# Another order of the operations within a step of a pipelined local attention, and the copy of v on ScalarE

**Trace summary.** How to read it: one execution, slowest core, us unless ns; L and a number is a source line. 1 busy time by engine, 2 the same in 40 slices (tenths; PEclk the granted TensorE clock), 3 DMA queues, 4 the chain that set the end, 5 groups by cost and what they waited for, 6 DMA issues and landing times. The chain is left out here.

```text
span 3239.7 us, 51853 instructions
## 1 busy us (share of the span) xinstructions
PE 2844.2 (88%) x18128; PEld 1358.2 (42%) x18128; DVE 2311.4 (71%) x3159; ACT 1752.4 (54%) x3590; POOL 2070.9 (64%) x1562
## 2 busy tenths in 40 slices
PE   3899889889989577777768999999999999999698
PEld 2445445444544244445532333333333333333466
DVE  5776777677666277467557777777777777777587
ACT  3556656665665256446524555555555555555487
POOL 4788888888888455335424666666666666666332
PEclk8999999999999789889878999999999999999799
DMA  4000000000000211011000000000000000000000
GB/s 86 1 1 1 1 1 1 1 1 1 1 1 1 50 24 27 24 25 26 17 16 1 1 1 1 1 1 1 1 1 1 1 1 1 1 1 1 21 20 26
DMA packets 45811, 31.55 MB, mean 10 GB/s; under 512 B 24654, under 2 KB 38528, under 8 KB 45568
## 3 DMA queue, kind: packets, MB, share of 16 engines
q1 hardware_dynamic: 45568, 28.43, 3.8%
HBM read 17.94 MB, written 1.05 MB: 6 GB/s over the span
## 5 line engine op out<-in xcount | busy, mean ns | idle before, releaser
L1588 POOL TENSOR_TENSOR at_acc_pool<-at_acc_pool,at_pT 128x512 f32<-128x512 f32 x576 | 771.3, 1339 | 381.5 <-ACT at_pT L1461 362.2
L1461 ACT ACTIVATE at_pT<-ps 128x512 f32<-128x512 f32 x1024 | 556.2, 595 | 448.8 <-PE ps L1379 448.8
L627 POOL TENSOR_TENSOR at_acc<-at_acc,at_pT 128x512 f32<-128x512 f32 (+3 forms) x512 | 626.6, 1224 | 140.2 <-ACT at_pT L400 83.4
L1493 DVE TENSOR_REDUCE at_negm<-ps 128x1 f32<-128x2048 f32 x256 | 586.7, 2292 | 139.1 <-PE ps L1360 135.2
L1388 PE MATMUL ps<-at_pT,V 128*64 128x512 f32 x2048 | 495.9, 605 | 0.7 <-ACT at_pT L1461 0.7
L400 ACT ACTIVATE at_pT<-ps 128x512 f32<-128x512 f32 (+3 forms) x640 | 307.3, 533 | 244.5 <-PE ps L241 172.9
L499 DVE TENSOR_REDUCE at_negm<-ps 128x1 f32<-128x128 f32 (+15 forms) x256 | 325.4, 1281 | 102.7 <-PE ps L276 102.5
L1378 PE MATMUL ps<-at_q_hh,k_hl 128*128 128x512 f16 x1024 | 392.3, 383 | 0.6 <-ACT at_pT L1461 0.6
L1379 PE MATMUL ps<-at_q_ml,k_uh 128*128 128x512 f16 x1024 | 389.1, 380 | 0.0
L259 PE MATMUL ps<-at_pT,at_V 128*64 128x512 f32 (+3 forms) x1280 | 282.2, 544 | 0.6 <-ACT at_pT L400 0.6
L274 PE MATMUL ps<-at_k_hh,at_q_hl 128*128 128x512 f16 (+3 forms) x640 | 160.9, 350 | 83.2 <-DVE at_negm L499 82.0
(11 more groups left out here) (251 smaller groups left out, 5757.2 us busy)
## 6 DMA issues: line engine op xcount, KB each, us to landing
loc_vs<-loc_v SPq DMA_DIRECT2D x64, 128.0 KB, 2.3
moe_w<-L_ffn_w SPq DMA_DIRECT2D x16, 256.0 KB, 3.0
loc_wqkv<-L_ffn_wqkv SPq DMA_DIRECT2D x3, 768.0 KB, 5.3
wo<-L_attn_wo SPq DMA_DIRECT2D x2, 512.0 KB, 9.2
wq<-L_attn_Wq SPq DMA_DIRECT2D x2, 512.0 KB, 5.5
WoD<-L_attn_Wo SPq DMA_DIRECT2D x2, 512.0 KB, 6.0
out<-x SPq DMA_DIRECT2D x4, 256.0 KB, 2.3
loc_h<-xf SPq DMA_DIRECT2D x8, 127.0 KB
```

Source lines behind the costliest of these rows:

```text
L627: pool.tensor_tensor(mine[:, cols], first[:, cols], pT[(s + kt) % RING][:, cols], ALU.add).then_inc(added, 1)
L1461: nc.scalar.activation(pT[kt % RING][:], ps[:, ST + kt % 2, :], ACT.Exp).then_inc(probs_ready, 1)
L1493: nc.vector.tensor_reduce(negm[u % 2][:, m:m + 1], ps[:, MX:MX + 4, :].rearrange("p b n -> p (b n)"), AX_X, ALU.max, negate=True).then_inc ...
L1588: pool.tensor_tensor(mine[:], first[:], pT[b][:], ALU.add).then_inc(added["pool"], 1)
```

**Starting point.**

| | before |
|---|---|
| time, median | 3243.6 us |
| profiled execution, its time | 3241.41 us |
| profiled execution, its span | 3239.7 us |
| TensorE (PE) busy | 2844.2 us, 88% |
| VectorE (DVE) busy | 2311.4 us, 71% |
| GpSimd (POOL) busy | 2070.9 us, 64% |
| ScalarE (ACT) busy | 1752.4 us, 54% |
| granted TensorE clock, mean | 0.954 |
| first q projection / last addition of y in the local stage | 1132.2 us / 1620.0 us |

**Task.**

```python
def shift_token(t):            # second half of the channels from the token before
...
def _layer(x, wqkv, qs, ksc, wo, lg, lb, w1, b1, w2, b2):
    h = shift_token(x)
    q, k, v = jnp.split(h @ wqkv, 3, axis=-1)
    q, k, v = (to_heads(q), to_heads(k), to_heads(v))
    q = l2norm(q) * qs
    k = l2norm(k) * ksc
    q, k = rotary_xpos(q, k)   # q*cos + rotate_half(q)*sin, scaled by position
    o = local_attention(q, k, v)   # WINDOW = 64: own window and the one before, causal, softmax
    x = x + o @ wo
    h = shift_token(x)
...
    return x + h @ w2 + b2
```

**Patch.** It reorders operations within a step, on three engines. On TensorE the q and k matmuls of tile `tau` come ahead of the transposition of tile `tau - 2`. On ScalarE the copy of q and k out of PSUM comes first in the step, the first half of the transposed probabilities is copied before the transposed q and k, and the copy of v out of its bank, which VectorE made, is now made here, between the copies of the output (`oT`) and of the next tile's transposed input (`hT`). On VectorE the cosine product (`cos_ready`) is taken one step later, for tile `tau - 1`; the addition that ends the rotation comes behind it; the maximum of the scores (`negm`) comes before the scaling of q and k; and the sum of squares and what follows it come last, behind the addition of y.

```diff
--- before.py
+++ after.py
@@ -993,6 +993,16 @@
             pe.wait_ge(cleared, 1)
             with pe.Fori(0, LAYERS) as i:
                 for tau in steps():
+                    j = tau
+                    if 0 <= j < NT:
+                        if j == 0:
+                            pe.wait_ge(w_in, i * 64 + 64)
+                        pe.wait_ge(xT_out, i * NT + j + 1)
+                        if j > 0:
+                            pe.wait_ge(raw_ready, i * NT + j)
+                        ht = hT[:, j * P:(j + 1) * P]
+                        nc.tensor.matmul(ps[:, B_Q, :], ht, wqkv[:, 0:INNER], start=True, stop=True)
+                        nc.tensor.matmul(ps[:, B_K, :], ht, wqkv[:, INNER:2 * INNER], start=True, stop=True).then_inc(qk_ready, 1)
                     j = tau - LAG_S
                     if 0 <= j < NT:
                         pe.wait_ge(qk_scaled, i * NT + j + 1)
@@ -1004,16 +1014,6 @@
                         for m in range(LH):
                             mm = nc.tensor.transpose(ps[:, B_QT + m // 4, m % 4 * P:(m % 4 + 1) * P], flat[:, m, :], const["ident"][:])
                         mm.then_inc(qkT_turned, 1)
-                    j = tau
-                    if 0 <= j < NT:
-                        if j == 0:
-                            pe.wait_ge(w_in, i * 64 + 64)
-                        pe.wait_ge(xT_out, i * NT + j + 1)
-                        if j > 0:
-                            pe.wait_ge(raw_ready, i * NT + j)
-                        ht = hT[:, j * P:(j + 1) * P]
-                        nc.tensor.matmul(ps[:, B_Q, :], ht, wqkv[:, 0:INNER], start=True, stop=True)
-                        nc.tensor.matmul(ps[:, B_K, :], ht, wqkv[:, INNER:2 * INNER], start=True, stop=True).then_inc(qk_ready, 1)
                     j = tau - LAG_O
                     if 0 <= j < NT:
                         pe.wait_ge(p_scaled, i * NT + j + 1)
@@ -1117,6 +1117,12 @@
             act.wait_ge(cleared, 1)
             with act.Fori(0, LAYERS) as i:
                 for tau in steps():
+                    j = tau
+                    if 0 <= j < NT:
+                        act.wait_ge(qk_ready, i * NT + j + 1)
+                        if j >= 2:
+                            act.wait_ge(rot_ready, i * NT + j - 1)
+                        nc.scalar.activation(raw[j % 2][:], ps[:, B_Q:B_K + 1, :].rearrange("p a (k e) -> p a k e", e=HD), ACT.Copy).then_inc(raw_ready, 1)
                     j = tau - LAG_S
                     if 0 <= j < NT:
                         act.wait_ge(qkT_turned, i * NT + j + 1)
@@ -1124,19 +1130,15 @@
                             nc.scalar.activation(kT[j % 2][:, :, 0:WIN], kT[(j - 1) % 2][:, :, P:P + WIN], ACT.Copy)
                         else:
                             nc.scalar.activation(kT[0][:, :, 0:WIN], ps[:, B_KT, :].rearrange("p (k n) -> p k n", n=P)[:, :, 0:WIN], ACT.Copy)
+                    j = tau - LAG_O
+                    if 0 <= j < NT:
+                        act.wait_ge(pT_turned, i * NT + j + 1)
+                        nc.scalar.activation(pT[j % 2][:, 0:4, :], ps[:, B_S, :].rearrange("p (k n) -> p k n", n=P), ACT.Copy).then_inc(pT_outA, 1)
+                    j = tau - LAG_S
+                    if 0 <= j < NT:
                         nc.scalar.activation(qT[j % 2][:], ps[:, B_QT, :].rearrange("p (k n) -> p k n", n=P), ACT.Copy)
                         nc.scalar.activation(kT[j % 2][:, :, WIN:WIN + P], ps[:, B_KT, :].rearrange("p (k n) -> p k n", n=P), ACT.Copy)\
                             .then_inc(qT_out, 1)
-                    j = tau - LAG_O
-                    if 0 <= j < NT:
-                        act.wait_ge(pT_turned, i * NT + j + 1)
-                        nc.scalar.activation(pT[j % 2][:, 0:4, :], ps[:, B_S, :].rearrange("p (k n) -> p k n", n=P), ACT.Copy).then_inc(pT_outA, 1)
-                    j = tau
-                    if 0 <= j < NT:
-                        act.wait_ge(qk_ready, i * NT + j + 1)
-                        if j >= 2:
-                            act.wait_ge(rot_ready, i * NT + j - 1)
-                        nc.scalar.activation(raw[j % 2][:], ps[:, B_Q:B_K + 1, :].rearrange("p a (k e) -> p a k e", e=HD), ACT.Copy).then_inc(raw_ready, 1)
                     j = tau
                     if 0 <= j < NT:
                         act.wait_ge(raw_ready, i * NT + j + 1)
@@ -1145,6 +1147,13 @@
                     if 0 <= j < NT:
                         act.wait_ge(o_ready, i * NT + j + 1)
                         nc.scalar.activation(oT[j % 2][:], ps[:, B_X, :].rearrange("p (k n) -> p k n", n=P), ACT.Copy).then_inc(o_out, 1)
+                    j = tau
+                    if 0 <= j < NT:
+                        act.wait_ge(v_ready, i * NT + j + 1)
+                        if j >= RV:
+                            act.wait_ge(o_ready, i * NT + j - RV + 1)
+                            act.wait_ge(v_shifted[(j - RV + 1) % RV], shifted(i, j - RV + 1))
+                        nc.scalar.activation(V[j % RV][:], ps[:, B_V, :], ACT.Copy).then_inc(v_out, 1)
                     j = tau + 1
                     if 0 <= j < NT:
                         act.wait_ge(xT_turned, i * NT + j + 1)
@@ -1216,15 +1225,17 @@
                         statistics(group_after(tau, 2))
                     if tau == NT + LAG_O - 2:
                         normed(0)
+                    j = tau - LAG_O
+                    if 0 <= j < NT:
+                        dve.wait_ge(pT_turned, i * NT + j + 1)
+                        nc.vector.tensor_copy(pT[j % 2][:, 4:8, :], ps[:, B_S + 1, :].rearrange("p (k n) -> p k n", n=P)).then_inc(pT_outB, 1)
                     j = tau - 1
                     if 0 <= j < NT:
-                        for ready in (cos_ready, sinA_ready, sinB_ready):
-                            dve.wait_ge(ready, i * NT + j + 1)
-                        nc.vector.tensor_tensor(qk[j % RQ][:], qk[j % RQ][:], sq[j % 2][:], ALU.add).then_inc(rot_ready, 1)
-                        dve.wait_ge(rot_ready, i * NT + j + 1)
-                        dve.wait_ge(rinv_ready, i * NT + j + 1)
-                        nc.vector.tensor_tensor(qk[j % RQ][:].rearrange("p a k e -> p (a k) e"), qk[j % RQ][:].rearrange("p a k e -> p (a k) e"),
-                                                rinv[j % 2][:].unsqueeze(2).to_broadcast([P, 2 * LH, HD]), ALU.mult).then_inc(qk_scaled, 1)
+                        w = wtab[:, :, j, :].unsqueeze(2)
+                        dve.wait_ge(raw_ready, i * NT + j + 1)
+                        if j >= RQ:
+                            dve.wait_ge(qkT_turned, i * NT + j - RQ + 1)
+                        nc.vector.tensor_tensor(qk[j % RQ][:], raw[j % 2][:], w[:, 0:4:2].to_broadcast([P, 2, LH, HD]), ALU.mult).then_inc(cos_ready, 1)
                     j = tau - LAG_S - 1
                     if 0 <= j < NT:
                         g = group_after(tau, 2)
@@ -1234,39 +1245,35 @@
                         nc.vector.reciprocal(rsum[j % 2][:], sums[j % 2][:]).then_inc(rsum_ready, 1)
                         if g is not None:
                             aggregates(g)
-                    j = tau - LAG_O
-                    if 0 <= j < NT:
-                        dve.wait_ge(pT_turned, i * NT + j + 1)
-                        nc.vector.tensor_copy(pT[j % 2][:, 4:8, :], ps[:, B_S + 1, :].rearrange("p (k n) -> p k n", n=P)).then_inc(pT_outB, 1)
-                    j = tau
-                    if 0 <= j < NT:
-                        w = wtab[:, :, j, :].unsqueeze(2)
-                        dve.wait_ge(raw_ready, i * NT + j + 1)
-                        if j >= RQ:
-                            dve.wait_ge(qkT_turned, i * NT + j - RQ + 1)
-                        nc.vector.tensor_tensor(qk[j % RQ][:], raw[j % 2][:], w[:, 0:4:2].to_broadcast([P, 2, LH, HD]), ALU.mult).then_inc(cos_ready, 1)
-                    j = tau
-                    if 0 <= j < NT:
-                        dve.wait_ge(sq_ready, i * NT + j + 1)
-                        nc.vector.tensor_reduce(ss[j % 2][:].rearrange("p (a k) -> p a k", a=2), sq[j % 2][:], AX_X, ALU.add).then_inc(ss_ready, 1)
-                        dve.wait_ge(v_ready, i * NT + j + 1)
-                        if j >= RV:
-                            dve.wait_ge(o_ready, i * NT + j - RV + 1)
-                            dve.wait_ge(v_shifted[(j - RV + 1) % RV], shifted(i, j - RV + 1))
-                        nc.vector.tensor_copy(V[j % RV][:], ps[:, B_V, :]).then_inc(v_out, 1)
-                        dve.wait_ge(ss_ready, i * NT + j + 1)
-                        nc.vector.tensor_scalar(ssc[j % 2][:], ss[j % 2][:], 1e-24, 0.0, ALU.max, ALU.add).then_inc(ssc_ready, 1)
-                        nc.vector.tensor_tensor(sq[j % 2][:, :, :, 0:half], raw[j % 2][:, :, :, half:HD],
-                                                w[:, 1:4:2, :, 0:half].to_broadcast([P, 2, LH, half]), ALU.mult).then_inc(sinA_ready, 1)
+                    j = tau - 1
```

(31 more changed lines are left out.)

**Forecast.** The prediction took a cycle of waits through TensorE's wait for y to set the local stage's 12.80 us step. Savings of 2 x (12 x 3.0 + 8 x 0.5) = 80 us gave 3164 us, range 3135 to 3200.

**Effect.** New time over old: 0.9773, so faster.

The kernel after takes 3168.55 us (median of 4 runs, 3166.17 to 3169.07) against 3242.03 us before: a ratio of 0.9773, with a 95% interval of 0.9756 to 0.979, so 73.5 us less. The profiled execution has a span of 3164.4 us (3239.7 before), and TensorE a mean granted clock of 0.966 (0.954).

The account below looks back on a forecast made before the run.

Parts of the forecast that it names:

- A cycle of waits, not engine work, sets the step: Local stage's steady state: no engine fills the 12.80 us step (VectorE busy 9.33, ScalarE 8.10, TensorE 10.05 us); waits set it.
- The cycle runs through TensorE's wait for y: Local stage: TensorE idles 2.48 us until VectorE's addition of y; the transposition, then q and k, come only after it.
- A full step falls from 12.80 us by 3.0 us, 12 such steps in each layer: 72 us: Local stage, two layers of 12 full steps: each step goes from 12.80 to 9.8 us, 3.0 us less.
- Eight partial steps a layer gain 0.5 us each: 8 us: Local stage, two layers: 8 partial steps in each gain perhaps a sixth as much as full ones, 0.5 us each.
- VectorE loses 0.68 us a step with the v copy: Local stage: without the v copy VectorE's work goes from 9.33 to 8.65 us a step; ScalarE comes to 8.7.
- Half clock becomes rarer, not counted on: TensorE, q and k matmuls: granted clock of 0.53, near 1.2 GHz, should be rarer; if it stays, a step takes about 10.3 us.
- ScalarE becomes a new cycle, 3255 us: Local stage: ScalarE's fixed order holds TensorE at half clock, steps 13.2 us, kernel about 3255 us; chance of slower 0.04.

**Why the prediction was right, and where its parts were not.**

Main cause: two cycles of waits of nearly equal length tied TensorE, ScalarE and VectorE together in every step of the local stage, and the change cuts both, so the mean full step falls from 12.2 to 9.74 us. One goes from the copy of q and k through VectorE's chain of products and sums to the maximum of the scores, the exponentials and the next copy; the other from the addition of y (the projected output) through the transposition of q and k and the matmuls queued behind it. Part of the gain is TensorE's clock, which was at half level for a part of the 13 longer ones of 22 full steps before and of none after: 13 x 1.53 = 20 us of the 53.8 that these steps gave, by an estimate from their two lengths (12.81 and 11.28 us). With TensorE's order put back alone the kernel took 3202.95 us, with VectorE's order put back alone 3202.06 us, against 3168.55 us with both. Each is needed for some 34 us of the 73.5. With the v copy put back on VectorE it took 3176.61 us, 65.7 us less than the kernel before beside it, more than the 56.5 us of the two orders alone added up (that kernel also had ScalarE's new order).

- *A cycle of waits, not engine work, sets the step.* Right. VectorE's work over the 11 full steps was 101.3 us before and 100.5 us after, while their time went from 134.8 to 107.2 us. After the change VectorE's work does set it: it is busy 8.60 of the 9.13 us of a usual step.
- *The cycle runs through TensorE's wait for y.* Half right. That wait of 2.48 us was real, but the prediction named one cycle where there were two. TensorE's new order alone brought 13.9 us; VectorE's alone 42.6 us; the v copy's move alone 34.8 us. They add to 91.3 us, more than the whole change: the cuts overlap.
- *A full step falls from 12.80 us by 3.0 us, 12 such steps in each layer: 72 us.* Mis-sized. 12.80 us was the longer of two lengths (12.81 us in 13 full steps and 11.28 us in 9, mean 12.2), and from tile 4 to tile 15 there are 11 steps. The end point, 9.8 us forecast and 9.74 measured, was close, in part by luck: it was taken between 9.3 us for VectorE's work with some waits and 10.3 us with q and k at half clock, but no full step ran at half clock, the usual one took 9.13 us, and the mean is longer for steps of 10.1 to 11.3 us in which VectorE has more to do. The starting point was the longer kind of step. These stretches gave 53.8 us.
- *Eight partial steps a layer gain 0.5 us each: 8 us.* Mis-sized the other way: 22.2 us while the pipeline fills and 0.2 us while it drains. While it fills, the copy of q and k of tile 2 no longer stands behind the transposition for tile 0: it starts 10.2 us after that of tile 0, where it was 15.0 us. Both orders are needed for this as well: filling two layers took 78.3 us before, 77.6 with TensorE's order alone, 75.7 with VectorE's alone, and 56.1 after. The two errors nearly cancel, 76 us found against 80 forecast; that the total came out within 5 us is luck.
- *VectorE loses 0.68 us a step with the v copy.* Right in kind, but only 8.1 us of time hang on it in the new order (3176.61 us with it put back). VectorE's work did not fall by 0.68 us a step, to 8.65, but came to 100.5 / 11 = 9.1 us: without the copy the clamp of the sums of squares takes 1.25 us in place of 0.16 and the sine product 0.69 in place of 1.47, and the busy time of 11 steps is lower by 2.4 us, or 0.22 a step, as much as the mean step is shorter (9.74 against 9.96 and 9.93).
- *Half clock becomes rarer, not counted on.* It went altogether from the full steps of the kernel after (granted clock 0.91 before, 1.00 after). Before, the stretch under the k matmul at 0.53, the level of 1.2 GHz, came after VectorE had kept TensorE idle for 2.5 us. The 12.8 us from 1194.5 to 1207.3, a step of the longer kind, had a mean of 0.87, and the 12.8 us behind them, which hold one of the shorter kind, 0.97; the two lengths differ by 1.53 us, so about that is what the half clock cost where it fell. The wait is not the whole condition: before the step at full clock TensorE had been idle for 2.76 us (until 1207.36), longer than before the one that fell. The Trainium skill, "TensorE: Matmul & The Clock Gate", section "HAM oscillation — how this bites in real kernels", describes a kernel whose waits between short groups of matmuls send the clock to half level over and over. The traces agree in part: the clock fell over and over where TensorE waited 2.5 to 2.8 us in nearly every step, though not in each of them; with VectorE's order alone, where about half of the waits were 1.6 us, it fell in four of 22 full steps, all behind longer ones (2.17 to 2.69 us); and in the full steps after, where the waits were under 1 us but for the first of each layer (1.8 us), it did not fall.
- *ScalarE becomes a new cycle, 3255 us.* This did not come. ScalarE is busy 90.6 of 107.2 us in the full steps after, yet the output matmuls of the usual step wait last for VectorE's copy of the transposed probabilities (done at 1195.29), not for ScalarE's (1195.06). The step is 9.13 us and not 13.2, and TensorE's clock stays at 1.00.

ScalarE's own new order was never run alone, so its share stays open. While TensorE keeps its old order, ScalarE's order and the v copy's move together bring nothing: 3202.95 us with both beside VectorE's order, 3199.65 us with VectorE's order alone.

**What to carry to other kernels.**

In a software pipeline with one in-order program for each engine, look at what each instruction stands behind as well as at what it waits for: an operation that the next step hangs on (here the maximum of the scores) belongs ahead of work that has a whole step to spare, and a matmul that has its inputs belongs ahead of one that waits. Follow every cycle once around before counting on a cut: where a second one is only a little shorter, one cut alone shows little (13.9 us here) and the second cut pays for both. Take the length of a step as a mean over many steps, and count the filling steps by themselves. Where an operation has two inputs from two engines, look which copy ends last: here VectorE's half of the probabilities, 0.23 us behind ScalarE's, ties the new step to VectorE's work.

**What the runs showed of the hardware.**

A small VectorE operation can last until a GpSimd operation that began before it ends. The clamp of 128 x 16 elements took 0.17 us where it started before GpSimd's product of 128 x 512 elements, and 0.94 us where it started 0.35 us after it, ending at 1192.47 us with that product (1192.44); in the kernel after it takes 1.25 us, from 1193.44 to 1194.69, and GpSimd's product ends at 1194.65. Which operation pays follows from the order: with the v copy put back on VectorE into the kernel after, the sine product is the one that starts behind GpSimd's, and takes 1.47 us in place of 0.69, while the clamp takes 0.16. The Trainium skill, "SBUF — State Buffer", section "SBUF: two separate sides", says that VectorE and GpSimd share one pair of ports, which whoever starts first holds for its whole instruction, where VectorE's instruction has two inputs in SBUF or runs in a mode that uses both port pairs; the ends that coincide agree with that. That the clamp runs in such a mode is not shown here. So a cut on VectorE can bring more than the operation that it removes, or less, through what the next one then overlaps. No run here put the clamp elsewhere by itself, so how much of the 34.8 us of the v copy's move comes from it is not shown.
